# Weight splits moved three slots later, a barrier wait moved behind the barrier, scores reordered, first gate/up products split by columns, two feature transposes moved ahead

**Profile.** How to read it: one execution, slowest core, us unless ns; L and a number is a source line. 1 busy time by engine, 2 the same in 40 slices (tenths; PEclk the granted TensorE clock), 3 DMA queues, 4 the chain that set the end, 5 groups by cost and what they waited for, 6 DMA issues and landing times. The chain is left out here.

```text
span 1650.6 us, 26125 instructions
## 1 busy us (share of the span) xinstructions
PE 1535.9 (93%) x9128; PEld 1394.1 (84%) x9128; DVE 1142.7 (69%) x2766; ACT 817.8 (50%) x1701; POOL 415.4 (25%) x552
## 2 busy tenths in 40 slices
PE   6978899999999999999999999999879879789798
PEld 5978889989988998988998998898757669767598
DVE  5467468758767866897888888877558969536612
ACT  3332764663573484476467357438546521346411
POOL 3242204202211220320320210456017500347000
PEclk9999899999999999999999999999989999999999
DMA  7757123223223313412322321222184339133343
GB/s 233 210 152 206 43 60 112 72 60 92 63 62 91 93 43 80 123 37 57 110 76 47 85 76 43 52 82 81 46 283 141 136 119 352 46 118 99 153 176 103
DMA packets 139086, 177.97 MB, mean 108 GB/s; under 512 B 54386, under 2 KB 104818, under 8 KB 137442
## 3 DMA queue, kind: packets, MB, share of 16 engines
q1 hardware_dynamic: 138802, 176.22, 35.3%
q10 hardware_dynamic: 144, 0.00, 0.0%
HBM read 134.12 MB, written 44.06 MB: 108 GB/s over the span
## 5 line engine op out<-in xcount | busy, mean ns | idle before, releaser
L170 POOL TENSOR_TENSOR keep_c_lo<-keep_home,keep_c_hi 128x256 fp32r<-128x256 f32 x192 | 137.4, 746 | 745.1 <-ACT keep_c_hi L982 490.6
L1186 DVE TENSOR_TENSOR a_p_lo<-a_ps,a_p_hi 128x400 fp32r<-128x400 f32 x384 | 219.0, 571 | 129.2 <-ACT a_p_hi L996 125.9
L1070 DVE TENSOR_REDUCE keep_home<-a_ps 100x2 f32<-100x512 f32 x392 | 254.0, 679 | 32.9 <-PE a_ps L1314 28.5
L992 ACT ACTIVATE a_ps<-a_ps 128x400 f32<-128x400 f32 (+1 forms) x416 | 204.1, 491 | 63.4 <-PE a_ps L33 63.4
L996 ACT ACTIVATE a_p_hi<-a_ps 128x400 fp32r<-128x400 f32 (+1 forms) x416 | 209.7, 504 | 42.3 <-PE a_ps L1383 5.4
L946 ACT ACTIVATE a_k_hi<-a_ps 96x256 fp32r<-96x256 f32 (+1 forms) x288 | 109.0, 378 | 171.7 <-PE a_ps L33 168.2
L1600 POOL TENSOR_TENSOR t_c_lo<-keep_home,t_c_hi 128x256 fp32r<-128x256 f32 (+1 forms) x168 | 113.3, 712 | 248.9 <-ACT t_c_hi L1593 167.8
L1314 PE MATMUL a_ps<-a_k_hi,keep_q_ring_hi 96*100 96x256 f32 (+1 forms) x896 | 168.1, 276 | 6.8 <-ACT a_k_hi L946 2.8
L31 PE MATMUL a_ps<-keep_c_hi,keep_wkv 128*128 128x256 f32 x576 | 168.8, 293 | 5.1 <-PEq L349 5.1
L1060 DVE TENSOR_TENSOR a_k_lo<-a_ps,a_k_hi 96x256 fp32r<-96x256 f32 (+1 forms) x288 | 121.3, 421 | 73.8 <-ACT a_k_hi L946 67.3
L31 PE MATMUL a_ps<-keep_q_ring_hi,a_k_hi 97*128 97x400 f32 (+1 forms) x416 | 152.4, 366 | 17.5 <-DMA keep_q_ring_hi<-a_tmax 10.6
(11 more groups left out here) (297 smaller groups left out, 3564.9 us busy)
## 6 DMA issues: line engine op xcount, KB each, us to landing
keep_home<-in_ctxT SPq DMA_DIRECT2D x40, 512.0 KB, 4.5
keep_home<-in_ctxT SPq DMA_DIRECT2D x16, 1024.0 KB, 6.6
t_c_hi<-f_hi_scratch SPq DMA_DIRECT2D x20, 768.0 KB, 5.7
t_c_lo<-f_lo_scratch SPq DMA_DIRECT2D x20, 768.0 KB, 7.3
f_hi_scratch<-keep_home SPq DMA_DIRECT2D x30, 256.0 KB, 2.9
f_lo_scratch<-keep_home SPq DMA_DIRECT2D x30, 256.0 KB, 4.1
keep_home<-in_ctxT SPq DMA_DIRECT2D x8, 840.0 KB, 7.1
keep_home<-recip_scratch SPq DMA_DIRECT2D x32, 150.0 KB, 2.7
```

Of the source, the lines that this page charges most:

```text
L170: last = nc.gpsimd.tensor_tensor(keep["c_lo"][:, slot, k, 0:n], keep["raw"][:, k, 0:n], keep["c_hi"][:, slot, k, 0:n].bitcast(F32), ALU.su ...
L992: nc.scalar.activation(bank, bank, ACT.Exp, scale=scale).then_inc(exp_done, 1)
L1070: nc.vector.tensor_reduce(maxima[:, heads[0]:heads[-1] + 1, at], ps[0:T, S0 + n % 3, 0:len(heads) * keys].rearrange("p (h k) -> p h k", h= ...
L1186: nc.vector.tensor_tensor(low[rows, s % RING, :], ps[rows, S0 + s % S_BANKS, 0:G * T], p_hi[rows, s % RING, :].bitcast(F32), ALU.subtract) ...
```

**Timings so far.**

| what | value |
|---|---|
| median of three runs | 1653.83 us |
| the profiled execution, its span | 1652.45 us, 1650.6 us |
| PE / DVE / ACT / POOL busy | 93% / 69% / 50% / 25% |
| 160 to 180 us: PE busy, granted clock | 10.42 of 20.00 us, 0.66 |
| 1215 to 1241 us: PE busy, granted clock | 13.37 of 26.00 us, 0.71 |
| 1334 to 1350 us: PE busy, granted clock | 9.48 of 16.00 us, 0.79 |
| 1558 to 1575 us: PE busy, granted clock | 10.33 of 17.00 us, 0.70 |
| PE's wait for a_tmax in the query tile, 0 to 240 us | 10.6 us, once |

**Computes.**

```python
x = x + tanh(g_xattn[0]) * L0_xattn(layernorm(x), ctx)   # 16 heads of 96, 4 key/value heads, softmax over ctx + x
x = x + tanh(g_ffn[0]) * L0_ffn(layernorm(x))            # four streams, mixed by a 50-step Sinkhorn matrix
x = x + tanh(g_xattn[1]) * L1_xattn(layernorm(x), ctx)   # one head of 512; the values are the raw features
x = x + tanh(g_ffn[1]) * L1_ffn(layernorm(x))            # silu(x Wg) * (x Wu), then Wd; inner width 1376

# L1_xattn
Q = text @ Wq.T + bq; K = features @ Wk.T + bk
attended = softmax(Q @ K.T / sqrt(512)) @ features
```

**Change tried.**

`W_SKIP` moves every weight piece three slots of the early stage later, so batch 0 handles two pieces instead of five and the last batch takes the last one and the last store. The sync queue's two waits for stored rows and weights leave the end of the early block and stand at the start of the first attention block. In the first attention block ScalarE rounds queries and the first features ahead of the Sinkhorn exponential and loads no function table there, VectorE splits features ahead of the Sinkhorn sums, and six Sinkhorn steps beside it (`SIDE_START`) go. A score bank's 12 products come part by part (four high x high, four with the queries' low part, four with the features' low part), each part with its own wait. The transposes of a half's first two feature tiles stand in front of its first scores. At the end of an attention block the transposes of the last batch but one go ahead of the last three weighing steps, and the first two chunks' gate and up products are made for the first 300 columns there: three of the four groups before the last batch's transposes and one after; `gate_up` adds the other 100 columns.

```diff
@@ -115,7 +115,7 @@
 
 ROUND_AFTER = {FIRST_GROUP[c + 1] - 1: c + 2 for c in range(NCH - 2)}
 AHEAD = (6, 14)
-W_PER_BATCH = 5
+W_PER_BATCH, W_SKIP = 5, 3
 
 HY_RESIDUAL, HY_STATS, HY_RSTD, HY_NORM, HY_TURN, HY_COPY, HY_LOGITS, HY_MEAN, HY_YN, HY_RSTD2, HY_LOGIT_ROWS = (
     8, 9, 11, 14, 17, 18, 19, 20, 20, 21, 23)
@@ -671,6 +671,7 @@
             keep[n] for n in ("rows_chain", "rows_var", "rows_root", "rows_xn"))
         w1_in, small_in = keep["w1_in"], keep["small_in"]
         f_in, f_split, f_stored = (sem("f_" + n) for n in ("in", "split", "stored"))
+        keep["rows_stored"], keep["weights_stored"] = stored, f_stored
 
         def f_piece(n):
 
@@ -774,8 +775,8 @@
                         sp.dma_start(raw, of).then_inc(f_in, 16)
 
                 def weights_at(b, i):
-                    if W_PER_BATCH * b + i <= 3 * NFC:
-                        next_weights(W_PER_BATCH * b + i)
+                    if 0 <= W_PER_BATCH * b + i - W_SKIP <= 3 * NFC:
+                        next_weights(W_PER_BATCH * b + i - W_SKIP)
 
                 def batch(b, first, last):
                     load_chunk(sp, io, keep, b, 2)
@@ -864,8 +865,6 @@
                     sp.dma_start(first_feats[:, :, f0:f0 + n], io["ctxT"][0, :, :, f0:f0 + n]).then_inc(keep["moved"][c], 16)
                 store(B - 1, xn_ready, xn[:, :], io["xn_4"])
                 store(B - 1, yn_ready, yn[:, :, :].rearrange("p n c -> p (n c)"), io["yn_4"])
-                sp.wait_ge(stored, 48 * B + 64)
-                sp.wait_ge(f_stored, 32 * 3 * NFC)
 
             @block.gpsimd
             def _(pool):
@@ -902,8 +901,8 @@
                     ins.then_inc(mixed, 1)
 
                 def split_weights(b, i):
-                    n = W_PER_BATCH * b + i
-                    if n < 3 * NFC:
+                    n = W_PER_BATCH * b + i - W_SKIP
+                    if 0 <= n < 3 * NFC:
                         (raw, high), _, _ = f_piece(n)
                         pool.wait_ge(f_in, 16 * (n + 1))
                         nc.gpsimd.tensor_copy(high.bitcast(F32R), raw).then_inc(f_split, 1)
@@ -1476,7 +1475,7 @@
 
 
 SCORES_AT, WEIGH_LAG, NATURAL_RING = 3, 3, 6
-SCORE_PRODUCTS = [(k, part) for k in range(NK) for part in range(3)]
+SCORE_PRODUCTS = [(k, part) for part in (0, 2, 1) for k in range(NK)]
 PER_STEP = len(SCORE_PRODUCTS) // ((NF - SCORES_AT) // NSB)
 TURN_STEPS = (2, 6, 10)
 EXP_STEPS = (1, 2, 3)
@@ -1492,7 +1491,6 @@
 W_RING, H_RING = 4, 3
 CHUNK_IN, CHUNK_ALL = 2 * NK * 128, 2 * NK * 128 + D
 
-SIDE_START = 3
 SIDE_EARLY, SIDE_MORE, SIDE_FEED = 3, (1, 7, 8, 11), 18
 SIDE_BETWEEN = 3
 
@@ -1724,10 +1722,14 @@
         f0, n = SB[c]
         for i in products:
             k, part = SCORE_PRODUCTS[i]
+            if i == NK and c == 0:
+                pe.wait_ge(self.qs_ready, b + 1)
+            if i == 2 * NK:
+                pe.wait_ge(self.c_ready, NSB * b + (c + 1))
             if i == 0:
-                pe.wait_ge(self.c_ready, NSB * b + (c + 1))
+                pe.wait_ge(self.c_hi_ready, NSB * b + (c + 1))
                 if c == 0:
-                    pe.wait_ge(self.qs_ready, b + 1)
+                    pe.wait_ge(self.qs_hi_ready, b + 1)
                 pe.wait_ge(self.exp_done, max(NSB * b + (c + 1 - NSB), 0))
             mm = pe.matmul(self.ps[0:T, self.S0 + c, 0:n], (self.qs_lo if part == 2 else self.qs_hi)[:, k, :],
                            (self.c_lo if part == 1 else self.c_hi)[:, c, k, 0:n],
@@ -1748,14 +1750,19 @@
         pe.wait_ge(self.n_ready, NF * b + (t + 1))
         pe.matmul(out, self.pT_hi[0:n, g, t % TG, :], self.n_lo[0:n, at, :], start=False, stop=t == NF - 1).then_inc(self.weighed, 1)
 
+    def turn_features(self, pe, b, t):
+        f0, n = FT[t]
+        pe.wait_ge(self.n_ready, max(NF * b + (t - 1), 0))
+        for k in range(NK):
+            mm = pe.transpose(self.ps[0:n, self.N0 + t % 2, k * 128:(k + 1) * 128], self.feats[:, self.slot(b), k, f0:f0 + n],
+                              self.keep["ident"][:, :])
+        mm.then_inc(self.n_turned, 1)
+
     def tensor_features(self, pe, b):
         ps, ident, last = self.ps, self.keep["ident"], b % HB == HB - 1
         for t in range(NF):
-            f0, n = FT[t]
-            pe.wait_ge(self.n_ready, max(NF * b + (t - 1), 0))
-            for k in range(NK):
-                mm = pe.transpose(ps[0:n, self.N0 + t % 2, k * 128:(k + 1) * 128], self.feats[:, self.slot(b), k, f0:f0 + n], ident[:, :])
-            mm.then_inc(self.n_turned, 1)
+            if b % HB or t > 1:
+                self.turn_features(pe, b, t)
             if t in TURN_STEPS:
                 g = TURN_STEPS.index(t)
                 pe.wait_ge(self.exp_done, NSB * b + min(NSB, g + 1))
@@ -2019,16 +2026,30 @@
                                                 scalar=self.keep["tanh"][0:T, 3:4], in1=self.x_rows[:, b, :],
                                                 op0=ALU.mult, op1=ALU.add).then_inc(self.out_ready, 1)
 
+    def gate_or_up(self, pe, i, j, cols):
+        n = FC[i % NFC][1]
+        hi, lo = (self.inner(self.weights(c, i)) for c in self.flat_c)
+        for k in range(NK):
+            mm = split_product(pe, self.ps[0:n, self.G0 + 2 * (i % 2) + j, cols], hi[:, j, k, 0:n], lo[:, j, k, 0:n],
+                               self.xnT[0][:, k, cols], self.xnT[1][:, k, cols], k == 0, k == NK - 1)
+        return mm
+
+    def early_gate_or_up(self, pe, half, f, j):
+
+        i = NFC * half + f
+        pe.wait_ge(self.raw_in[f % W_RING], self.raw_count(i))
+        pe.wait_ge(self.xnT_ready, self.turn_count(HB * half + HB - 2) + 1)
+        if half:
+            pe.wait_ge(self.h_lo_ready, i - 1)
+        self.gate_or_up(pe, i, j, EARLY_COLS)
+
     def gate_up(self, pe, half, f):
-        i, n, ps = NFC * half + f, FC[f][1], self.ps
+        i = NFC * half + f
         pe.wait_ge(self.raw_in[f % W_RING], self.raw_count(i))
         if i >= 2:
             pe.wait_ge(self.h_lo_ready, i - 1)
-        hi, lo = (self.inner(self.weights(c, i)) for c in self.flat_c)
         for j in range(2):
-            for k in range(NK):
-                mm = split_product(pe, ps[0:n, self.G0 + 2 * (i % 2) + j, 0:HALF], hi[:, j, k, 0:n], lo[:, j, k, 0:n],
-                                   self.xnT[0][:, k, :], self.xnT[1][:, k, :], k == 0, k == NK - 1)
+            mm = self.gate_or_up(pe, i, j, LATE_COLS if f < 2 else slice(0, HALF))
         mm.then_inc(self.gu_done, 1)
 
     def down(self, pe, half, f):
@@ -2133,6 +2154,9 @@
     return slice(b % HB * T, (b % HB + 1) * T)
 
 
+EARLY_COLS, LATE_COLS = slice(0, HALF - T), slice(HALF - T, HALF)
+
+
 def attend_half(t, half):
 
 
@@ -2146,6 +2170,9 @@
         @block.sync
         def _(sp):
             if half == 0:
+                sp.wait_ge(keep["rows_stored"], 48 * B + 64)
+                sp.wait_ge(keep["weights_stored"], 32 * 3 * NFC)
+
                 def load_rows(i, part):
                     sp.dma_start(t.x_rows[:, part, :], io["x1_4"][part].rearrange("b t d -> t b d")).then_inc(t.rows_in[i], 16)
 
@@ -2181,15 +2208,16 @@
 
         @block.scalar
         def _(act):
-            nc.scalar.preload_act_table_set("natural_log_exp_and_others")
-            if half == 0:
+            if half:
+                nc.scalar.preload_act_table_set("natural_log_exp_and_others")
+            else:
                 t.take_queries(act, first)
+                t.round_features(act, first, 0)
                 t.sk.exponentials(nc, act, SK_EXP)
-                t.round_features(act, first, 0)
+                t.round_features(act, first, 1)
                 t.sk.exponentials(nc, act, SK_LN)
-                t.round_features(act, first, 1)
+                t.round_features(act, first, 2)
                 t.sk.exponentials(nc, act, SK_EXP2)
-                t.round_features(act, first, 2)
             t.round_features(act, first + 1, 0)
             for b in batches:
                 t.scalar_features(act, b)
@@ -2203,12 +2231,11 @@
                 next(t.side)
                 t.sk.softmax_rows(nc, dve, SK_ROWS)
                 t.split_queries(dve, first)
+                t.split_features(dve, nc.vector, first, 0)
                 t.sk.softmax_rows(nc, dve, SK_SUMS)
-                t.split_features(dve, nc.vector, first, 0)
+                t.split_features(dve, nc.vector, first, 1)
                 t.sk.softmax_rows(nc, dve, SK_COLS)
-                for c in range(1, NSB):
-                    t.beside(dve, SIDE_START)
-                    t.split_features(dve, nc.vector, first, c)
+                t.split_features(dve, nc.vector, first, 2)
             for c in range(NSB - 1):
                 t.bank_maximum(dve, first, c)
                 if half == 0:
@@ -2224,15 +2251,22 @@
 
         @block.tensor
         def _(pe):
+            pe.wait_ge(t.loaded[0], Q_MOVED + 16 * first + 16)
+            for turn in range(2):
+                t.turn_features(pe, first, turn)
             for c in range(NSB):
```

(8 more changed lines are left out.)

**Outcome.** New time over old: 0.9896, so faster.

The changed kernel took 1637.59 us (median of 4 runs, 1633.27 to 1639.49) against 1654.1 us before (4 runs): a ratio of 0.9896, with a 95% interval of [0.9867, 0.9926]. It is 1% faster, 16.5 us by the medians; the two profiled spans, 1650.6 and 1635.7 us, are 14.9 us apart.

A forecast was written before the change was run, and what follows sets the result against it. The prediction took TensorE to bound the kernel almost everywhere, with gains where it idles and resumes at a lower clock. Terms of 10, 8 and 12 us made 30 us, a few leaking back: 1626 us, range 1612 to 1641 us.

The forecast's parts named there:

- The wait for the maxima in batch 0: Batch 0, query tile: TensorE's 10.59 us wait mostly goes, with 2 to 3 us of slow clock; 10 us off.
- the way to no gain: Output weights and copies hold the maxima; late pieces block GpSimd and sync queue 5 to 14 us; ends about 1652 us.
- The first boundary: From VectorE's end at 1215.17 us to the first score at 1225.25 us: 8 us off.
- Opening the block without the landed stores: First boundary: the moved waits for stores give back about 3 us.
- the scores' earlier end: First boundary: high products need no low part; the last bank's low parts then set the end of the scores.
- the moved transposes: First boundary: two tiles' transposes (1 us) fill the hole ahead of the scores.
- the missing table load: First boundary: the table load no longer made gives back 1.28 us.
- The ends of the two attention blocks: Each block end: thirty-six products of 300 columns fill the 5.05 us hole; 6 us off each, 12 in all.
- the products behind the boundary: Behind each attention block's end: products that started at half the clock, 0.33 us apart, counted within the 6 us each.
- The extra issue of the split: Behind each attention block: the remaining 48 products of 100 columns cost an estimated 2 us more issue.
- Leaks: A few of the 30 us leak back where VectorE or a queue becomes the next limit.

**Why the prediction was right in its direction and too large in its sum.**

I predicted 1626 us, 28 us faster, from four places worth 10, 8, 6 and 6 us. The kernel took 1637.59 us, 16.5 us faster. The direction and the largest cause were right; three sizes were not. By the same events in the two traces the gain adds up so: 11.6 us to the end of batch 0, 4.2 us given back from there to the last projection of batch 7, 5.0 us at the first boundary, 2.2 us at the first block end, 2.0 us given back behind the feed-forward there, 1.8 us in the second half and 0.5 us at the very end, 14.9 us in all.

**The wait for the maxima in batch 0, taken at 10 us: right, and the main cause of the gain.** TensorE's wait of 10.59 us is gone, and by the end of batch 0 the changed kernel is 11.6 us ahead, of 14.9 us at its end. With the weight pieces shifted and nothing else the kernel took 1644.37 us, 0.9937 [0.9915, 0.996] of the kernel before. The queue's place in front of a store had held the maxima, as forecast: with only the sync queue's order moved, the way from the maxima to the first product that needs them fell from 16.70 to 9.54 us. With the pieces shifted it is 6.9 us; there the output weights and copies start 7 us earlier, which is the likely reason and was not tested by itself. The order alone didn't show in the time (0.9994 [0.9975, 1.0012]): its median lies 3.6 us over its profiled run, whose mean granted clock was above that of the nine other runs, and what lowered theirs stays open.

**What the shift costs in the last batch: missing from the sum.** I named it only as a part of the way to no gain. GpSimd now splits a piece among the last batch's mixing steps, TensorE waits 2.2 us for a context chunk's low part, and the last batch gives back 3.9 us of the 11.3. With no piece left there (the pieces two slots later and not three) that wait was gone and the kernel took 1633.27 us, an interval that overlaps the changed kernel's. How much of the 3.9 us the piece costs was not settled: against the kernel before the last batch was 0.8 to 3.9 us longer in the five traces with a piece there, and 1.5 us in the one of that run.

**The first boundary, taken at 8 us: it gave 5.0 us.** Opening the block without the landed stores gave 2.7 us to ScalarE's first operation there, about as I had it. In the three traces with the waits at the end of the early block it opens 3.0 to 3.3 us after VectorE's last operation, in the five with the waits moved 0.6 us after it. The rest was mis-sized: I counted the scores' earlier end, and the moved transposes, as time gained. The scores do start 7.1 us earlier, counted from the last projection, but TensorE then waits 4.22 us, not 1.79 us, for VectorE, which makes the softmax bias and then the low part of the feature rows. From VectorE's first operation in the block to the end of the last bank's low part it took 11.50 us, 13.77 before, and that 2.3 us is the other part of the 5.0; how it divides between the missing table load, the new order and the six Sinkhorn steps, no run shows. With the two tiles' transposes back behind the scores the third tile starts at the same distance from the last projection, 34.12 us. They filled a hole that was not the limit.

**The ends of the two attention blocks, taken at 6 us each: about 2 us each.** The mechanism that I described took place: the holes of 5.05 and 1.47 us are filled. Without the early products the kernel took 1641.09 us, 3.5 us more, with intervals that overlap; the traces agree. From the transposes of a half's second batch to the output transposes the two halves took 2.2 and 2.3 us less than before, and 0.7 and 0.6 us less without the early products. So these gave 1.5 and 1.7 us, and the rest goes with the transposes of the last batch but one, moved ahead of the last weighing. Two steps failed.

- I forecast that the products behind the boundary would no longer run at half the clock. From the middle of them on they did: the 48 products of 100 columns began 0.111 us apart, and while they ran the clock fell, to 0.53 over 11 us at the first boundary and to 0.57 over 8 us at the second, with no wait of TensorE over 0.62 us between the early products and the fall. At 0.57, 8 us hold an estimated 3.4 us (8 x 0.43) less work than at full clock, which is most of what the second half lacks from 6 us. With those products made 400 columns wide again the clock stayed at 1.00 behind both boundaries, and the kernel took 1637.89 us: the work made twice cost about what the clock gave back.
- In the first half little more speed would have come through. There VectorE mixes the streams beside the feed-forward (busy 9.36 of 11 us in the slow stretch). In the profiles of two variants (the weight pieces two slots later, and the two tiles' transposes put back) the clock held behind the first boundary with the narrow products. There the way from the last batch's transposes to the feed-forward's output transposes was only 1.3 us shorter, and TensorE waited 4.5 us for ScalarE's rounding at its end, behind VectorE's mixing.

The extra issue of the split, taken at 2 us, is 3.2 us at full clock: 48 products at 0.138 and at 0.111 us against 48 at 0.183 us. The Trainium skill, "TensorE: Matmul & The Clock Gate", section "LDWEIGHTS", gives a weight load of 128 columns as 128 / 1.2 ns, an estimate of 107 ns; the trace's 0.111 us for the narrow products agrees. That they are paced by their weights and not by their columns fits this; no run here varied the weights.

**Leaks, expected as "a few" without a place.** Between the first feed-forward's output transposes and the second half's queries 2.0 us went again, 1.7 of them in 16 transposes: they took 3.65 us at a granted clock of 0.50, 1.96 us at 1.00 before. The shift of the pieces alone, which issues the same instructions there as the kernel before, showed the same 3.65 us, so that loss is not the work of the changes in the late stage. All six traces with the pieces shifted show 3.58 to 3.65 us and the two without 1.96 us; why stays open.

**What to carry to other kernels.**

Before work is moved into a hole, look at which engine ends the next stage: a hole filled ahead of a stage that another engine paces comes back behind it, as with the two transposes and with the first feed-forward. When a queue issues in program order, look for a wait on a landed store in front of the small transfers that the critical engine needs, and price the place to which the store is moved as well. Splitting a product by columns makes each weight load twice, so the narrow part may cost issue time (here 3.2 us a half) and, as in four of six cases here, clock.

**What was not expected of the hardware.**

The granted clock fell while TensorE was busy, with no wait over 0.62 us ahead of the fall: among 48 back-to-back products with weights of 128 by 128 and 100 columns, each with its own weight load, it went from 1.00 to 0.50, at four of the six block ends profiled with them (one of three in the first half, three of three in the second). At the two block ends profiled with products of 400 columns behind the same early products it didn't fall.

The same instructions don't always meet the same clock. With the narrow products the 11 us at the first boundary ran at 0.53 in one profile and at 1.00 in two others. Times of one kernel, the one with the two tiles' transposes put back, lay in two groups 8 us apart, the faster with mean clocks of 0.982 and 0.984 and the slower with 0.976 to 0.978. The Trainium skill, "TensorE: Matmul & The Clock Gate", section "Part 1: The HAM clock gate", says that the number of slow products differs from run to run with the phase in which the kernel starts. That the clock differs between runs of one program agrees; that the phase at the start is the reason, no run here shows. A difference of 2 to 4 us is read better from the distance between two events than from the end of the run.
